# Products on cleared memory, and two clears of work memory, placed ahead of the first patch's low parts

**Profile.** The page is one execution under the profiler, slowest core; times in us unless marked ns, Lnnn a source line. Parts: engine busy times, 40 slices in busy tenths (PEclk is TensorE's granted clock), DMA queues, the critical chain, the costliest instruction groups (busy, mean ns, idle before and its releaser), DMA issues.

```text
span 790.6 us, 16853 instructions
## 1 busy us (share of the span) xinstructions
PE 765.0 (97%) x5960; PEld 748.5 (95%) x5960; DVE 505.9 (64%) x1277; ACT 295.2 (37%) x569; POOL 255.8 (32%) x228
## 2 busy tenths in 40 slices
PE   6878999999999999998999999999999999999998
PEld 6868999999999999988999999999999999999997
DVE  6867777777778754599555555555555555555554
ACT  6544222222222236663433333333333333333332
POOL 5650220220242047534333333333333333333332
PEclk9989999999999999999999999999999999999999
DMA  7300010000003010002223323322332233222122
GB/s 258 143 27 2 28 28 1 27 27 0 0 0 108 2 41 1 1 1 87 67 102 101 90 73 101 101 101 65 104 105 107 61 105 101 101 90 71 62 62 102
DMA packets 25908, 52.37 MB, mean 66 GB/s; under 512 B 3344, under 2 KB 20624, under 8 KB 25872
## 3 DMA queue, kind: packets, MB, share of 16 engines
q1 hardware_dynamic: 25872, 51.90, 20.4%
HBM read 50.08 MB, written 1.81 MB: 66 GB/s over the span
## 4 chain that ended last, share of the span: by engine, by line
PE 88%; DVE 8%; ACT 1%; POOL 1%; issue 1%; DMA 1%; SPq 0%; DVEq 0%; ACTq 0%
PE bank L427 26%; PE bank L428 25%; PE bank L429 25%; PE bank L531 4%; PE bank L559 3%; PE bank L536 3%; PE bank L518 2%; DVE moving_parts L775 1%; DMA gated_heads<-in_w_tok 1%; PE bank L460 1%; DVE small L867 1%; POOL moving_parts L1433 1%; DVE router L1004 0%; DVE router L1016 0%; PE bank L468 0%
## 5 line engine op out<-in xcount | busy, mean ns | idle before, releaser
L1528 POOL TENSOR_TENSOR gated_heads<-gated_heads 128x392 f32<-128x392 f32 x128 | 132.3, 1034 | 274.8 <-ACT gated_heads L1349 273.9
L1102 DVE TENSOR_TENSOR gated_heads<-bank,gated_heads 128x392 f32<-128x392 f32 x136 | 76.7, 567 | 165.8 <-POOL gated_heads L1528 144.7
L427 PE MATMUL bank<-xn_hi,weights_even 128*128 128x392 f32 x416 | 147.1, 354 | 5.1 <-DVE gated_heads L1102 2.6
L428 PE MATMUL bank<-xn_hi,weights_even 128*128 128x392 f32 x416 | 143.5, 345 | 0.0
L429 PE MATMUL bank<-xn_lo,weights_even 128*128 128x392 f32 x416 | 142.7, 343 | 0.0
L427 PE MATMUL bank<-xn_hi,weights_odd 128*128 128x392 f32 x384 | 134.0, 349 | 0.0
L428 PE MATMUL bank<-xn_hi,weights_odd 128*128 128x392 f32 x384 | 130.8, 341 | 0.0
L429 PE MATMUL bank<-xn_lo,weights_odd 128*128 128x392 f32 x384 | 130.1, 339 | 0.0
L1349 ACT ACTIVATE gated_heads<-bank 128x392 f32<-128x392 f32 x136 | 67.5, 500 | 166.6 <-PE bank L429 166.5
L1354 ACT ACTIVATE moving_parts<-gated_heads 128x392 fp32r<-128x392 f32 x136 | 71.6, 529 | 98.2 <-DVE gated_heads L1102 98.2
L427 PEld LDWEIGHTS bank<-xn_hi,weights_even 128*128 128x128 f32 x416 | 79.3, 191 | 7.1 <-DVE gated_heads L1102 2.9
(11 more groups left out here) (154 smaller groups left out, 1384.9 us busy)
## 6 DMA issues: line engine op xcount, KB each, us to landing
gated_heads<-comb_dram SPq DMA_DIRECT2D x128, 196.0 KB, 3.3
weights_raw<-in_w_ffn SPq DMA_DIRECT2D x17, 768.0 KB, 5.7
weights_raw<-in_w_qkvg SPq DMA_DIRECT2D x8, 512.0 KB, 3.7
gated_heads<-in_patches SPq DMA_DIRECT2D x4, 588.0 KB, 6.5
gated_heads<-in_patches SPq DMA_DIRECT2D x4, 392.0 KB, 4.7
out_ch<-token_store SPq DMA_DIRECT2D x4, 392.0 KB, 2.3
weights_raw<-in_w_o SPq DMA_DIRECT2D x2, 512.0 KB, 5.7
gated_heads<-in_patches SPq DMA_DIRECT2D x4, 196.0 KB, 3.6
```

Source lines behind the costliest of these rows:

```text
L427: pe.matmul(dst, wl, xh, start=first, stop=False)
L428: pe.matmul(dst, wh, xh, start=False, stop=False)
L1102: dve.tensor_tensor(hidden[e], bank[2 * e + 1][:, 0:BT], silu_g[e] if shared else weighted[e], ALU.mult).then_inc(s_hidden_done, 1)
L1528: pool.tensor_tensor(weighted[e], silu_g[e], comb[b % 2][:, e * BT:(e + 1) * BT], ALU.mult).then_inc(s_weighted_done, 1)
```

**Old kernel.**

| what | value |
|---|---|
| time, median of 3 runs | 793.4 us (793.07 to 794.28) |
| profiled execution: time / span | 792.4 us / 790.6 us |
| TensorE busy | 765.0 us, 97% of the span |
| VectorE / ScalarE / GpSimd busy | 505.9 / 295.2 / 255.8 us |
| TensorE busy, 0 to 6 us / 6 to 12 us | 0.60 / 5.33 us |
| TensorE busy, 45 to 50 us | 1.12 us |
| mean granted TensorE clock | 0.993 |

**Reference program.**

```python
def reference(x, ...):
    h = _L0_tok_ref(x, L0_tok_W, L0_tok_b)                 # patches @ W.T + b
    h = h + _L0_attn_ref(_layernorm(h, axis=-1), ...)      # decayed k v state, 16 heads of 64
    h = h + _L0_ffn_ref(_layernorm(h, axis=-1), ...)       # 32 routed experts, top 8, and shared ones
    return h
```

**Modification.** Two parts. On TensorE, four products of a cleared 128x128 weight by a cleared 128x256 input, both float32 views of `gate`, go into bank 5, which nobody reads then, ahead of the first block's projection; they wait for the first clear. On VectorE, the two clears move from behind block 0's six low parts to ahead of them.

```diff
@@ def _(pe):
+            def idle_products(count):
+                for _ in range(count):
+                    pe.matmul(bank[5][:, 0:2 * P], gate[:, 0:P], gate[:, 0:2 * P], start=True, stop=True)
+
+            pe.wait_ge(s_og_done, 1)
+            idle_products(4)
             patch_project(0, range(KP))
             pe.wait_ge(s_consts_in, 16 * 4)
@@ def _(dve):
             dve.memset(warm_in, 0.0).then_inc(s_warm, 1)
-            split_patches(0, range(KP))
-
             dve.memset(gate, 0.0).then_inc(s_og_done, 1)
             dve.memset(q_dec[:, :, :], 0.0).then_inc(s_zeroed, 1)
+            split_patches(0, range(KP))
             split_patches(1, range(0, KP, 2))
```

**Effect.** The edit hardly moved the run time (-0.17%).

| what | before | after |
|---|---|---|
| time, median of 22 runs each | 793.8 us (792.57 to 795.86) | 792.61 us (791.27 to 793.52) |
| ratio after / before | | 0.9983, 95% interval 0.9977 to 0.9989 |
| the profiled execution: time / span | 792.4 / 790.6 us | 793.17 / 791.4 us |
| TensorE busy, 0 to 6 us / 6 to 12 us | 0.60 / 5.33 us | 4.37 / 4.22 us |
| TensorE busy, 45 to 50 us | 1.12 us | 1.51 us |

The kernel became faster by some 1.2 us. Yet the two profiled spans go the other way by 0.8 us: before's profiled execution (792.4 us) was shorter than every one of its 22 timed runs, and after's (793.17 us) lies above the median of its own. An effect of 1 us in executions that scatter over 2 to 3 us can't be read from the difference of two spans; it has to be read stage by stage.

A forecast was written before the change was run, and what follows sets the result against it. The prediction took the chain over VectorE, then GpSimd with the first weight chunk's landing, as the bound: of 1.6 us about 0.9 passes on, 793.4 less 0.9 giving 792.5; leaning faster, it predicted 792.4 us, range 790.2 to 794.2.

The forecast's parts named there:

- That the two clears cost nothing ahead of the first low parts: VectorE at the start: clears of 0.39 and 1.04 us fit into 3.60 us of idle before 4.48 us.
- That taking the clears out brings VectorE 1.6 us forward: VectorE between first and second patch, 12.85 to 14.47 us: removing the clears advances it 1.6 us up to first layer norm.
- That about 0.9 of 1.6 passes on, since GpSimd's wait of 0.88 us is all that VectorE sets there: GpSimd before 25.09 us: its only later wait set by VectorE, through ScalarE's root, is 0.88 us, so about 0.9 passes.
- That the landing at 21.83 us stays where it is: GpSimd idles until the first chunk of projection weights lands at 21.83 us, which the change doesn't move.
- That the products bring the faster pace forward and end the first patch some 1.5 us earlier: TensorE at the start: four early products may bring its faster pace several microseconds forward, ending the first patch 1.5 us earlier.
- That this path doesn't set the end: TensorE's first patch: ending it some 1.5 us earlier does not set the end; the chain runs over VectorE.
- That table copies on VectorE could stretch more of GpSimd's subtractions, at 1.26 us each: GpSimd near 28.44 us: two more stretched subtractions, 1.26 us each, would give 795.0 us; slower was given 0.10.
- That what is gained is kept to the end: From GpSimd's part to the attention stage no further transfer is awaited, so the 0.9 us is kept.

The follow-up runs named there:

- the second profile of the changed kernel: The changed kernel, with nothing further altered, profiled once more: span 789.4 us; timed again against the kernel before, 791.83 us, ratio 0.9982.

**Why the prediction came out within its range, and which steps of it did not hold.**

A fall of 1.0 us was forecast (793.4 to 792.4), and the medians fell by 1.2.

**The main cause.** The kernel became faster mainly because the two clears no longer stand in VectorE's order between the first and the second patch block. With the clears moved and no products, the kernel took 792.55 us against 793.31 (ratio 0.999, 0.9982 to 0.9999); with the products and the same work on VectorE as before, 793.32 against 793.31. The whole change, timed beside these two, took 1.48 us off: 1.17 of it in the span, and 0.31 outside it, which goes with the four products; so the clears alone are about half of it. With the clears moved and one product in place of four, the mean span was 0.96 us shorter, but the time outside it 0.52 us longer, and the kernel's time was not clear of the one before (0.9995, 0.9987 to 1.0004). In two profiles whose third piece of input came at the same time, the first layer norm started at 22.24 us before and at 21.49 after, and GpSimd's low part that waits behind it at 25.09 and 24.34: 0.75 us each. From that low part to the end all eight profiles (of seven kernels) took 765.1 to 765.7 us.

**That the two clears cost nothing ahead of the first low part: right.** VectorE's first low part started at 4.49 us for 4.48, TensorE's first real product at 5.41 for 5.39. The four products, estimated at 3 us, took 3.78 and ended 0.25 us before it.

**That taking the clears out brings VectorE 1.6 us forward: wrong, it was 0.75.** This is the term that was mis-sized. VectorE's three low parts of the second block now run while GpSimd makes the other three, and took 3.99 us for 3.15. With GpSimd's three held back until VectorE was done they took 1.42, so the engines hinder one another; with the clears doubled in their old place they took 2.28. The Trainium skill, page "SBUF — State Buffer", section "Who interferes with whom", says that a VectorE instruction with two inputs in SBUF contends with a GpSimd instruction that reads SBUF; the subtractions here are of that kind and the trace agrees, 1.42 us against 3.99. The clears, in effect, had kept the two engines apart for a while.

**That about 0.9 of 1.6 passes on, since GpSimd's wait of 0.88 us is all that VectorE sets there: near in size, wrong in its way.** That wait did not shrink; it is still 0.89 us in the second profile of the changed kernel. It is the time from the layer norm to ScalarE's next high part, and it moved as a whole with GpSimd's cast, which started 0.49 us earlier there (21.34 for 21.83) and was shorter (1.13 us for 1.39). In no profile does that low part come less than 2.86 us behind the landing, and before the change it came 3.26 behind, so with the landing still at 21.83 us an estimated 0.40 us could have passed on, not 0.9. So 0.75 us came in, not 1.6, and by this estimate all of it could go out only because the chunk also landed earlier there. That the forecast lies near the measured time is in part luck: errors that offset each other, and a measured gain with 0.31 us outside the span that the sum had no term for.

**That the landing at 21.83 us stays where it is: not a fixed point.** The change doesn't move the issue of that transfer (14.22 us for 14.24 in the two profiles with equal arrival), but over the eight profiles it landed between 20.42 and 23.21 us, in the two of the changed kernel at 20.42 and 21.34. It does bound the chain, as was said, but by another way than a wait of GpSimd: in four of the eight, among them those of the clears alone and of one product, GpSimd's low part came 2.86 us behind the landing, because a tiny operation of the layer norm took 0.31 to 1.02 us instead of 0.17 and ended 0.02 to 0.03 us behind GpSimd's subtraction. Holding back GpSimd's odd low parts brought the layer norm another 0.5 us forward and the kernel took 792.0 us (ratio 0.9983), no less than the change. In such executions part of VectorE's gain is lost again; the profiles are too few to say how often.

**That the products bring the faster pace forward and end the first patch some 1.5 us earlier: the pace came early and went again.** The granted clock was 1.00 from 6 to 8 us and 0.50 from 10 to 12, behind a gap of 1.77 us in which TensorE waited for the second piece of input. The Trainium skill, page "TensorE: Matmul & The Clock Gate", "Part 1: The HAM clock gate", says that the gate follows how busy the engine has lately been; the trace agrees in this direction. In the two profiles with equal arrival, ScalarE could read the finished first patch at 15.62 us for 15.73, 0.11 us earlier. That this path doesn't set the end was right: the products alone gave 0.9999 (0.9991 to 1.0008).

**That table copies on VectorE could stretch more of GpSimd's subtractions, at 1.26 us each: it did not come.** The subtraction that took 2.30 us before took 2.32 and 2.30 in the two profiles of the changed kernel, and the three of the same form behind it 1.03 us and 2.00 to 2.01 for two, as before.

**That what is gained is kept to the end: right,** by the 765.1 to 765.7 us above.

**What stays open.** By means the whole change took off 0.77 us more than the clears alone. Of these, 0.32 lies outside the span: time less span was 1.77 us on average with four products and 2.08 to 2.09 without. What causes that no run shows. The rest, 0.45 us between mean spans of 790.12 and 790.57, is about twice the standard error of that difference (0.2 us). The products alone gained no span (791.48 us on average, 791.29 before), and with one product, with TensorE slow until 13.8 us, the mean span was 0.96 us under that of before, so TensorE's early pace is a poor reason for it. It may be scatter; it isn't settled. With two more clears in their old place the kernel took 0.7 us longer, but the interval (0.9996 to 1.0014) takes in no change.

**What to carry to other kernels.**

Work that nothing waits for yet belongs into an engine's idle time ahead of its first input, not between two pieces of its chain; but what is moved up behind it may then run beside another engine's work, as here, where half the gain was lost to that (0.75 us of 1.62 was left), so ask what each freed instruction will meet. Look, before warming up TensorE, at the stream of products behind the warm-up: here the next input left a gap of 1.77 to 2.31 us in all four profiles with four products, and the pace was lost again behind it; and TensorE wasn't what the end waited for. For an effect of a microsecond in a scatter of two or three, find the one event that the rest of the span follows, and compare it between executions whose inputs came at the same time.

**What the runs showed of the hardware that was not expected.**

- The time outside the span depends on products that lie inside it: 1.77 us on average (1.73 to 1.83) with four, 2.08 (1.75 to 2.49) with none, 2.59 (2.34 to 2.87) with one. What causes it no run here shows.
- The first 98x4 operation behind the layer norm's statistics took 0.17 us on VectorE or up to 1.02 us, and a later one of the same form 1.79 to 1.83 us in all eight profiles. Each of the long ones ended 0.02 to 0.03 us behind a subtraction of GpSimd. The layer norm's statistics, which read the banks, took 1.41 to 1.42 us in all eight profiles, beside GpSimd's work too.
- The same 512 KB transfer took from 5.7 to 8.1 us from its issue to GpSimd's cast of what it brought, over the eight profiles; in the two of the changed kernel it was issued at 14.73 and 14.22 us and landed at 20.42 and 21.34.
